# Reordering TensorE's and ScalarE's work around q's rows in a decoder layer: a unit of shifted scores for three filler products, values ahead of q's transposes

## Chip, cores and metric

The kernel runs on one core of a Trainium2 chip. The metric is device microseconds of one execution, as the median of several runs. A profiled execution of its own gives the trace.

## The reference

One decoder layer on x of 8 batches x 256 positions x 256 features, pre-norm, with three parts, each added to x:

```python
def retention(X, W_Q, W_K, W_V):              # on layernorm(x)
    Q, K, V = X @ W_Q, X @ W_K, X @ W_V
    A = einsum('btc,bsc->bts', Q, K) * D      # D[t, s] = 0.99 ** (t - s) for t >= s, else 0
    return swapaxes(A @ V, -2, -1).reshape(B, T, C)

def cross_attention(query, ctx):              # on layernorm(x); 16 heads of 16
    Q, K, V = heads(query @ wq.T), heads(ctx @ wk.T), heads(ctx @ wv.T)
    Q, K = rope(Q), rope(K)
    scores = einsum('bhqd,bhkd->bhqk', Q, K) / sqrt(16)      # causal
    return merge(softmax(scores) @ V) @ wo_w.T + wo_b

def ffn(x):                                   # on layernorm(x); 8 experts, the best 2 per token
    w, idx = top_k(softmax(x @ gate_w), 2);  w = w / w.sum(-1)
    return sum(w_e * ((silu(x @ w1[e]) * (x @ w3[e])) @ w2[e]) for e in idx)
```

## The kernel before

There are two parts. The first, some 300 us, does retention, cross attention and the routing for one batch after the other; the second runs the experts over 39 slots of 128 tokens. The change lies in the first.

The first part is a software pipeline of three stages. Each engine has its own program, and in each a function `body(s1, s2, s3, s0)` issues one pass: the batch `s1` in the first stage (retention, then the rows k, v and q of the attention), the batch before it, `s2`, in the second (scores, maxima, exponentials, weighted values), and the one before that, `s3`, in the third (projection, gate, routing). `s0` is the batch whose statistics are taken ahead. `stages` runs ten passes: pass 1 has no `s2`, passes 9 and 10 have no `s1`; passes 3 to 6 are two trips of a loop of two passes. Between engines only semaphores set the order; on an engine the order is as written out by hand.

TensorE (PE) writes to eight banks of its accumulation memory. Steps of the first stage take three banks in turn (`FIRST`), those of the second two double banks in turn (`SECOND`), and `unit` makes a step wait until what stood in its bank two or three steps before has been read. So the unit `e3` of the shifted scores waits for the exponential of `e1`, and `pv0` and `pv1`, the two halves of the weighted values, for the exponentials 4 and 5.

Around the change the steps of a pass are these:

- `scores` (L778) needs the copies of both halves of the split transposes of q (`qst0_sb`, `qst1_sb`); its first call stands right behind the context's transposes (`ctxT`) at the head of the pass. What it gives serves for the rows' maxima alone, which are transposed (`mT`).
- `shifted_scores` (L797), six units, gives scores less maxima. ScalarE (ACT) takes the exponential of each (`exp`, L506), GpSimd (POOL) sets masked entries to zero (`mask`, L336).
- `transposes("x1nT", ..., 6, "x1n")` (L719) first issues six products of a constant matrix that nobody reads (L723), then waits for the normalised rows `x1n` of VectorE (DVE), and transposes them (L728). ACT copies the result out (L492, `xnT`), and PE makes q's rows of it (`rows`, L737).
- DVE rotates q (`rotate`, L1195 to L1199), ACT rounds it to 16 bits (`round_turned`, L517), DVE takes the remainder (`remainder`, L1205, semaphore `q_lo`), PE transposes both (`split_pairs`, L774, `qst0` and `qst1`), ACT copies them out (`copy_pairs`, L524, tile `QS`).
- `weighted_values` (L825) is called for each half of the heads; a half needs three masked units. ACT copies each half out (`pv_s`).
- `places` counts tokens per expert ahead of each token; DVE adds the experts' bases (L1267), and PE waits for that as the last thing in a pass.

Of the kernel before, what the change touches and what calls it, by code (L numbers as in the profile page):

```python
# [18 lines left out]
B, T, D = 8, 256, 256  # L19
# [78 lines left out]
def build(nc, x, ctx, pos, w_q, w_k, w_v, wq, wk, wv, wo, wo_b, gate_w, w1, w3, w2, out):  # L98
# [3 lines left out]
    with ExitStack() as stack:  # L102
# [376 lines left out]
        def _(act):  # L479
# [9 lines left out]
            def copy_out(step, bt, dst, width, done):  # L489

                act.wait_ge(S[step + "_ps"], bt.c)
                nc.scalar.activation(dst, place(step, bt.par)[:, 0:width], ACT.Copy).then_inc(S[done], 1)  # L492
# [44 lines left out]
            def body(s1, s2, s3, s0):  # L537
                if s1:
                    copy_out("ctxT", s1, flat(ctxT[s1.par][:]), KB * T, "ctxT_sb")

                    act.wait_ge(S["vc_ps"], s1.c)
                    if isinstance(s1.b, int):
                        act.wait_ge(S["vones"], 2)
                    nc.scalar.activation(vone[s1.par][:, :, 0:DK], place("vc", s1.par).rearrange("p (h d) -> p h d", d=DK),
                                         ACT.Copy).then_inc(S["vone"], 1)
                    copy_out("xnT", s1, flat(xnT[s1.par][:]), KB * T, "xnT_sb")
                if s3:
                    copy_out("atT", s3, flat(atT[:]), KB * T, "atT_sb")
                if s1:
                    if s1.first:  # L550
                        for at in range(2):
                            act.wait_ge(S["g_in_ps"], at + 1)
                            nc.scalar.activation(est[at][:, 0:KB * D], banks[4 + at], ACT.Copy).then_inc(S["g_in_sb"], 1)
                        act.wait_ge(S["g_ps"], 1)
                        nc.scalar.activation(wmat["WQ"][:].rearrange("p k d -> p (k d)"), banks[6], ACT.Copy).then_inc(S["g_sb"], 1)
                if s3 and not s2:

                    act.wait_ge(S["pv1_ps"], B)
                    for part, ready in enumerate(("w1_ready", "w3_ready")):
                        act.wait_ge(S[ready], 2 * 16)  # L560
                        round_weights(wsplit[:, 2 * WSIZE + part * KB * F:2 * WSIZE + (part + 1) * KB * F], part)
                if s1:
                    round_turned(s1, "k")
                    copy_out("qT", s1, flat(qT[s1.par][:]), KB * T, "qT_sb")
                    copy_out("v", s1, flat(v[s1.par][:]), TB * D, "v_sb")
                if s2:
                    act.wait_ge(S["mT_ps"], s2.c)
                    nc.scalar.activation(mT[:], place("mT", s2.par)[:, 0:T // 2].bitcast(BF16), ACT.Copy).then_inc(S["mT_sb"], 1)
                if s1:
                    copy_pairs(s1, "kst0", KS)  # L570
                    copy_pairs(s1, "kst1", KS)
                    if s1.first:
                        first_expert(0)
                        first_expert(1)
                if s3:

                    act.wait_ge(S["x2"], s3.c)
                    dst = out[s3.b:s3.b + 1] if isinstance(s3.b, int) else out[bass.ds(s3.b, 1)]
                    act.dma_start(dst.rearrange("a (j p) d -> p (a j) d", p=P), x2[:]).then_inc(S["stored"], 16)
                    copy_out("x2nT", s3, flat(x2nT[:]), KB * T, "x2nT_sb")  # L580
                if s2:
                    exp(s2, 0)
                    exp(s2, 1)
                    exp(s2, 2)
                if s1:
                    copy_out("x1nT", s1, flat(xnT[s1.par][:]), KB * T, "x1nT_sb")
                    if s1.first:
                        first_expert(2)
                if s2:
                    exp(s2, 3)  # L590
                if s3:
                    act.wait_ge(S["dl"], s3.c)
                    nc.scalar.activation(ex[:], dl[:], ACT.Exp).then_inc(S["ex"], 1)
                if s2:
                    exp(s2, 4)
                if s1:
                    round_turned(s1, "q")
                if s2:
                    exp(s2, 5)
                if s2:  # L600
                    copy_out("pv0", s2, pv[0][:], 2 * T, "pv0_sb")
                if s1:
                    copy_pairs(s1, "qst0", QS)
                    copy_pairs(s1, "qst1", QS)
                if s2:
                    copy_out("pv1", s2, pv[1][:], 2 * T, "pv1_sb")

            stages(act, body)

# [74 lines left out]
        def _(pe):  # L684
# [216 lines left out]
            def body(s1, s2, s3, s0):  # L901
                if s1:
                    pe.wait_ge(in_ready[s1.par], s1.loads)
                    transposes("ctxT", s1, cin[s1.par])
                if s2:
                    if s2.first:

                        pe.wait_ge(S["consts"], 1)
                    for name in ("kst0_sb", "kst1_sb", "qst0_sb", "qst1_sb"):
                        pe.wait_ge(S[name], s2.c)  # L910
                    scores(s2, 0)
                if s3:
                    weighted_rows(s3, 0)
                if s1:
                    pe.wait_ge(S["ctxT_sb"], s1.c)
                    rows("k", s1, ctxT[s1.par], wmat["wkT"])
                if s2:
                    scores(s2, 1)
                if s3:
                    weighted_rows(s3, 1)  # L920
                if s1:
                    rows("vc", s1, ctxT[s1.par], wmat["wvT"])
                    pe.wait_ge(S["xn"], s1.c)
                    transposes("xnT", s1, xn[s1.par])
                if s2:
                    scores(s2, 2)
                if s3:
                    attention_transposed(s3)
                if s1:

                    pe.wait_ge(S["xnT_sb"], s1.c)
                    if s1.first:
                        scores_weight()
                    columns("qT", s1, wmat["WQ"], xnT[s1.par])
                if s2:
                    scores(s2, 3)
                if s3:
                    pe.wait_ge(S["atT_sb"], s3.c)
                    rows("proj", s3, atT, wmat["woT"])
                if s2:  # L940
                    scores(s2, 4)
                if s1:
                    rows("v", s1, xnT[s1.par], wmat["WV"])
                if s2:
                    scores(s2, 5)
                if s1:
                    retention_scores(s1)
                if s2:
                    maxima_transposed(s2)
                if s1:  # L950
                    pe.wait_ge(S["k_lo"], s1.c)
                    split_pairs("kst0", s1)
                    split_pairs("kst1", s1)
                    retention(s1)
                if s3:
                    pe.wait_ge(S["x2n"], s3.c)
                    transposes("x2nT", s3, x2n)
                if s2:
                    pe.wait_ge(S["mT_sb"], s2.c)
                    shifted_scores(s2, 0)  # L960
                if s2:
                    shifted_scores(s2, 1)
                if s3:
                    gate_logits(s3)
                if s2:
                    shifted_scores(s2, 2)
                if s1:
                    if s1.first:
                        pe.wait_ge(S["consts"], 1)
                    transposes("x1nT", s1, xn[s1.par], 6, "x1n")  # L970
                if s2:
                    shifted_scores(s2, 3)
                if s1:
                    pe.wait_ge(S["x1nT_sb"], s1.c)
                    rows("q", s1, xnT[s1.par], wmat["wqT"])
                if s2:
                    shifted_scores(s2, 4)
                    shifted_scores(s2, 5)
                    weighted_values(s2, 0)
                if s3:  # L980
                    places(s3)
                if s1:
                    pe.wait_ge(S["q_lo"], s1.c)
                    split_pairs("qst0", s1)
                    split_pairs("qst1", s1)
                if s2:
                    weighted_values(s2, 1)
                if s3:

                    pe.wait_ge(S["base"], s3.c)  # L990

            stages(pe, body)


# [507 lines left out]
```

## Time and profile before

| | |
|---|---|
| median of 3 runs | 719.25 us (716.34 to 721.15) |
| profiled execution | 719.29 us, of which the span from the first to the last instruction is 717.7 us |
| PE matmuls busy | 619.5 us, 86% of the span |
| DVE, ACT, POOL busy | 423.2, 288.8, 222.7 us |
| mean granted clock of PE | 0.949 of full |

Busy time is the time in which an engine executes an instruction; a stretch in which an engine waits for a semaphore is put down to the instruction that released it. Matmuls are pipelined, so the duration of one of them overlaps the next; the distance between starts is what a matmul costs. PE's granted clock is given as a share of 2.4 GHz, with 1.00 and 0.50 as its two levels.

### The profile page before, as it was taken

Reading aid. Unit: us, or ns where it says so; the run is one execution under the profiler, and the core shown is the slowest. Engines: PE = TensorE matmul, PEld = TensorE weight load, DVE = VectorE, ACT = ScalarE, POOL = GpSimd, SP = SyncE. Lnnn points to the kernel's source line nnn. Section 1 sums busy time; section 2 is a strip of 40 time slices with the busy share of each in tenths; the row PEclk is TensorE's granted clock in tenths of the full one; section 3 lists DMA queues with packets and bytes.
Section 4 is the critical chain, followed back from the end, with each engine's and each line's share of the span. In section 5 each row is a group of like instructions: output and inputs, shape, how many; then the busy total and the mean of one; then the engine's idle time right before and its main releaser. Section 6 shows DMA issues by size and latency. Waiting matters only on the chain.

```text
span 717.7 us, 19246 instructions
## 1 busy us (share of the span) xinstructions
PE 619.5 (86%) x7344; PEld 512.0 (71%) x7345; DVE 423.2 (59%) x817; ACT 288.8 (40%) x346; POOL 222.7 (31%) x268
## 2 busy tenths in 40 slices
PE   4779898989899989773288989989899999999993
PEld 3556666666666666442288979989898898999982
DVE  7376688777877887745434644636445364644340
ACT  2536545454545454342142524425243252522320
POOL 5021234343435343443302222322322323122222
PEclk9979999999999999976599999999999999999997
DMA  8301010101033000001423432524325243122110
GB/s 263 119 0 31 2 45 31 46 30 44 30 120 129 16 32 16 31 16 44 152 103 85 140 89 35 187 37 139 90 37 185 37 143 88 25 33 32 29 35 0
DMA packets 32217, 49.24 MB, mean 69 GB/s; under 512 B 4304, under 2 KB 25680, under 8 KB 32176
## 3 DMA queue, kind: packets, MB, share of 16 engines
q1 hardware_dynamic: 20192, 31.87, 13.1%
q0 software_dynamic: 9232, 14.19, 9.7%
q10 hardware_dynamic: 2752, 2.63, 1.1%
q8 instruction: 26, 0.43, 0.2%
q14 instruction: 15, 0.12, 0.1%
HBM read 36.93 MB, written 12.67 MB: 69 GB/s over the span
## 4 chain that ended last, share of the span: by engine, by line
PE 58%; DVE 12%; DMA 11%; issue 8%; ACT 5%; POOL 2%; DVEq 1%; POOLq 1%; ACTq 1%; SPq 0%
PE psum L1021 17%; PE psum L737 9%; PE psum L1032 9%; DMA out_dram<-x,meta 8%; PE psum L793 2%; DMA xrec<-xs 2%; PE psum L788 2%; PE psum L746 2%; PE psum L774 2%; PE psum L728 2%; PE psum L825 2%; PE psum L862 1%; ACT wsplit L530 1%; DVE split L1205 1%; ACT split L517 1%
## 5 line engine op out<-in xcount | busy, mean ns | idle before, releaser
L1021 PE MATMUL psum<-v,wsplit 128*128 128x128 f16 x2496 | 146.2, 221 | 2.6 <-issue 2.6
L1021 PEld LDWEIGHTS psum<-v,wsplit 128*128 128x128 f16 x2496 | 143.6, 99 | 4.1 <-issue 3.1
L1419 DVE TENSOR_TENSOR est<-psum,est 128x1024 f32<-128x1024 f32 x39 | 47.7, 1223 | 111.9 <-PE psum L1021 111.7
L450 POOL DMA_INDIRECT out_dram<-x,meta x39 | 70.7, 1813 | 111.7 <-DVE x L1460 98.2
L621 ACT ACTIVATE est<-psum 128x1024 f32<-128x1024 f32 x39 | 39.9, 1023 | 106.6 <-PE psum L1021 106.6
L1032 PE MATMUL psum<-wsplit,KS 128*128 128x256 f16 x624 | 74.0, 276 | 5.8 <-issue 2.8
L1021 PE MATMUL psum<-xn,wsplit 128*128 128x128 f16 x1248 | 71.8, 219 | 2.0 <-issue 1.9
L1021 PEld LDWEIGHTS psum<-xn,wsplit 128*128 128x128 f16 x1248 | 70.1, 98 | 4.3 <-issue 4.1
L1032 PEld LDWEIGHTS psum<-wsplit,KS 128*128 128x128 f16 x624 | 60.4, 99 | 16.6 <-issue 9.3
L444 POOL DMA_DIRECT2D xrec<-xs x41 | 23.6, 576 | 155.3 <-issue 151.7
L1277 DVE SCALAR_TENSOR_TENSOR wsplit<-raw_w,wsplit 128x2048 f32 (+1 forms) x24 | 54.4, 2291 | 23.9 <-ACT wsplit L530 19.4
L1218 DVE TENSOR_REDUCE m<-psum 128x4 bf16<-128x1024 f32 (+1 forms) x48 | 58.3, 1218 | 7.0 <-PE psum L793 6.9
L336 POOL TENSOR_SCALAR_AFFINE_SELECT wsplit<-wsplit 128x512 f32<-128x512 f32 (+1 forms) x48 | 39.7, 834 | 50.2 <-ACT wsplit L506 50.2
L506 ACT ACTIVATE wsplit<-psum 128x1024 f32<-128x1024 f32 x48 | 48.1, 1019 | 12.3 <-PE psum L810 11.4
L628 ACT ACTIVATE KS<-est 128x1024 f16<-128x1024 f32 x26 | 27.4, 1054 | 62.0 <-DVE est L1419 62.0
L530 ACT ACTIVATE wsplit<-raw_w 128x2048 f32 (+1 forms) x24 | 44.9, 1905 | 10.7 <-PE psum L1032 8.2
L1423 DVE TENSOR_TENSOR KS<-est,KS 128x1024 f16<-128x1024 f32 x26 | 31.8, 1224 | 23.6 <-ACT KS L628 23.6
L376 POOL TENSOR_SCALAR ve<-ag 128x2 f32<-128x2 f32 x24 | 7.2, 299 | 121.3 <-DVE ag L1177 121.3
L424 POOL DMA_INDIRECT xs<-rec,dest_i x32 | 33.3, 1042 | 22.0 <-DVE dest_i L1270 14.7
L1032 PE MATMUL psum<-wsplit,QS 128*128 128x256 f16 x312 | 37.9, 280 | 2.5 <-issue 1.2
L1032 PEld LDWEIGHTS psum<-wsplit,QS 128*128 128x128 f16 x312 | 30.7, 101 | 8.5 <-issue 4.1
L1003 PE MATMUL psum<-ident,xrec 128*128 128x128 f32 x80 | 16.6, 291 | 22.6 <-DMA xrec<-xs 20.9
(215 smaller groups left out, 982.8 us busy)
## 6 DMA issues: line engine op xcount, KB each, us to landing
raw_w<-in_L_ffn_w_dram SPq DMA_DIRECT2D x24, 1024.0 KB, 5.6
xrec<-xs POOLq DMA_DIRECT2D x42, 130.0 KB, 2.4
cin<-in_ctx_dram SPq DMA_DIRECT2D x8, 256.0 KB, 2.8
xin<-in_x_dram SPq DMA_DIRECT2D x8, 256.0 KB, 3.0
out_dram<-x ACTq DMA_DIRECT2D x8, 256.0 KB, 2.1
out_dram<-x,meta POOLq DMA_INDIRECT x39, 3.8
xs<-padrec ACTq DMA_DIRECT2D x4, 130.0 KB, 2.6
xs<-padrec SPq DMA_DIRECT2D x4, 130.0 KB, 2.9
```

Of the source, the lines that this page charges most:

```text
L336: return nc.gpsimd.affine_select(out=t, in_=t, pattern=pattern, compare_op=op, fill=fill, base=base_, channel_multiplier=cm)
L424: pool.indirect_dma_start(out=xs, out_offset=bass.IndirectOffsetOnAxis(ap=dest_i[s3.par][:, col:col + 1], axis=0), in_=rec[c][s3.par][:, j ...
L450: pool.indirect_dma_start(out=out_rows, out_offset=bass.IndirectOffsetOnAxis(ap=meta[k % UNROLL][:, 0:1].bitcast(U32), axis=0), in_=yw[k % ...
L506: nc.scalar.activation(dst, src, ACT.Exp, scale=SCALE).then_inc(exp_ready[u], 1)
L530: nc.scalar.activation(dst, raw_w[:, at], ACT.Copy, scale=WSCALE).then_inc(S["up_hi" if part < UP_PARTS else "down_hi"], 1)
L621: nc.scalar.activation(su[:], ring[2 * k % TURNS][:, :], ACT.Silu, scale=1.0 / WSCALE).then_inc(S["su"], 1)
L737: last = nc.tensor.matmul(r[:, j * D:(j + 1) * D], lhs[:, k, j * P:(j + 1) * P], w[:, k, :], start=(k == 0), stop=(k == KB - 1))
L1021: last = nc.tensor.matmul(r[:, f * P:(f + 1) * P], w, rows_[:, kb, :], start=(kb == 0 and n == 0), stop=(kb == KB - 1 and n == 2))
L1032: last = nc.tensor.matmul(ring[3][:, BANK:BANK + D], rows_[:, f, :], w, start=(f == 0 and n == 0), stop=(f == FB - 1 and n == 2))
L1218: V.tensor_reduce(dst, place(f"s{u}", bt.par).rearrange("p (o i k) -> p o i k", o=2, k=nk), AX.X, ALU.max).then_inc(S["m"], 1)
L1277: V.scalar_tensor_tensor(lo, raw_w[:, at], WSCALE, hi, ALU.mult, ALU.subtract).then_inc(S["up_split" if part < UP_PARTS else "down_split"], 1)
L1419: V.tensor_tensor(h[:], ring[(2 * k + 1) % TURNS][:, :], su[:], ALU.mult).then_inc(S["h"], 1)
```

## The change

On PE, unit 3 of the shifted scores moves from behind the transposes of the normalised rows to a place ahead of them, right behind unit 2; the filler products ahead of these transposes are three in the place of six; and the second half of the weighted values moves from behind q's split transposes to a place ahead of them, and of the wait for their input. On ACT, exponential 5 moves ahead of the rounding of q, and the copy of the second half of the values ahead of the two copies of q's split transposes.

```diff
                 if s2:
                     exp(s2, 4)
+                if s2:
+                    exp(s2, 5)
                 if s1:
                     round_turned(s1, "q")
                 if s2:
-                    exp(s2, 5)
-                if s2:
                     copy_out("pv0", s2, pv[0][:], 2 * T, "pv0_sb")
+                if s2:
+                    copy_out("pv1", s2, pv[1][:], 2 * T, "pv1_sb")
                 if s1:
                     copy_pairs(s1, "qst0", QS)
                     copy_pairs(s1, "qst1", QS)
-                if s2:
-                    copy_out("pv1", s2, pv[1][:], 2 * T, "pv1_sb")
...
                 if s2:
                     shifted_scores(s2, 2)
+                    shifted_scores(s2, 3)
                 if s1:
                     if s1.first:
                         pe.wait_ge(S["consts"], 1)
-                    transposes("x1nT", s1, xn[s1.par], 6, "x1n")
-                if s2:
-                    shifted_scores(s2, 3)
+                    transposes("x1nT", s1, xn[s1.par], 3, "x1n")
                 if s1:
                     pe.wait_ge(S["x1nT_sb"], s1.c)
                     rows("q", s1, xnT[s1.par], wmat["wqT"])
...
                 if s3:
                     places(s3)
+                if s2:
+                    weighted_values(s2, 1)
                 if s1:
                     pe.wait_ge(S["q_lo"], s1.c)
                     split_pairs("qst0", s1)
                     split_pairs("qst1", s1)
-                if s2:
-                    weighted_values(s2, 1)
                 if s3:
 
                     pe.wait_ge(S["base"], s3.c)
```

## Rows read from the trace of the kernel before

**Rows 1.** Busy time of the engines per pass, from one transposition of the context to the next

```profile
core 0: us, PE busy (x) PEld busy (x) DVE busy (x) ACT busy (x) POOL busy (x), PEclk, DMA share, GB/s
151.62:187.31 35.69, 32.69 (x319) 23.40 (x319) 28.60 (x65) 17.98 (x24) 13.83 (x20) 1.00 0.11 37
187.31:223.28 35.97, 34.26 (x323) 24.02 (x320) 28.41 (x65) 17.98 (x24) 14.57 (x20) 0.95 0.36 124
```

**Rows 2.** Timeline of TensorE, pass 5 (start us, us, engine, line, operation)

```profile
173.71 0.40 PE L805 MATMUL psum<-QS,KS 64*128 64x128 f16 x8
...
174.37 1.47 PE L723 MATMUL psum<-future,ident_b 128*128 128x512 bf16 x6
...
175.68 0.60 PE L728 MATMUL psum<-ident,xn 128*128 128x128 f32 x4
...
176.96 1.99 PE L737 MATMUL psum<-wqT,xnT 128*128 128x256 f32 x8
...
180.82 1.51 PE L825 MATMUL psum<-wsplit,vone 128*32 128x256 f32 x32 [0.55 <-ACT wsplit L506]
...
184.68 1.07 PE L774 MATMUL psum<-ident_h,split 128*128 128x128 f16 x16 [2.20 <-DVE split L1205]
...
185.88 1.51 PE L825 MATMUL psum<-wsplit,vone 128*32 128x256 f32 x32
...
187.90 0.40 PE L788 MATMUL psum<-KS,QS 64*128 64x128 f16 x8
```

**Rows 3.** Timeline of ACT, DVE and POOL in the same pass

```profile
172.27 1.94 ACT L506 ACTIVATE wsplit<-psum 128x1024 f32<-128x1024 f32 x2
...
176.31 0.60 ACT L492 ACTIVATE xnT<-psum 128x512 f32<-128x512 f32 x1 [0.81 <-PE psum L728]
...
179.65 1.02 ACT L506 ACTIVATE wsplit<-psum 128x1024 f32<-128x1024 f32 x1 [0.20 <-PE psum L810]
...
180.80 0.63 POOL L336 TENSOR_SCALAR_AFFINE_SELECT wsplit<-wsplit 128x512 f32<-128x512 f32 x1 [2.05 <-ACT wsplit L506]
...
181.59 0.69 DVE L1199 TENSOR_TENSOR turned<-turned,rot 128x512 f32<-128x512 f32 x1
...
182.31 1.06 ACT L517 ACTIVATE split<-turned 128x1024 f16<-128x1024 f32 x1 [1.64 <-DVE turned L1199]
...
183.40 1.22 DVE L1205 TENSOR_TENSOR split<-turned,split 128x1024 f16<-128x1024 f32 x1 [1.12 <-ACT split L517]
...
184.41 1.17 POOL L336 TENSOR_SCALAR_AFFINE_SELECT wsplit<-wsplit 128x1024 f32<-128x1024 f32 x1 [2.97 <-ACT wsplit L506]
...
185.34 1.94 ACT L524 ACTIVATE QS<-psum 128x1024 f16<-128x1024 f16 x2 [0.57 <-PE psum L774]
...
186.33 0.16 DVE L1267 TENSOR_TENSOR base<-base,psum 128x8 f32<-128x8 f32 x1
```

**Rows 4.** PE and its granted clock in one microsecond of pass 6

```profile
core 0: us, PE busy (x), PEclk, DMA share, GB/s
211.00:212.00 1.00, 1.00 (x4) 0.50 0.62 217
```

**Rows 5.** Timeline of TensorE, pass 6

```profile
210.06 2.54 PE L723 MATMUL psum<-future,ident_b 128*128 128x512 bf16 x6
...
214.18 1.99 PE L737 MATMUL psum<-wqT,xnT 128*128 128x256 f32 x8
...
223.87 0.40 PE L788 MATMUL psum<-KS,QS 64*128 64x128 f16 x8
```

**Rows 6.** Timeline of TensorE, pass 2, and the first scores after it

```profile
67.09 0.40 PE L805 MATMUL psum<-QS,KS 64*128 64x128 f16 x8 [1.23 <-ACT wsplit L506]
...
70.39 1.99 PE L737 MATMUL psum<-wqT,xnT 128*128 128x256 f32 x8
...
80.11 0.40 PE L788 MATMUL psum<-KS,QS 64*128 64x128 f16 x8
```

**Rows 7.** TensorE in one microsecond of pass 1, columns as in rows 4

```profile
33.00:34.00 1.00, 0.00 (x0) 1.00 0.70 241
```

**Rows 8.** Timeline of DVE and POOL, pass 4

```profile
145.65 0.69 DVE L1199 TENSOR_TENSOR turned<-turned,rot 128x512 f32<-128x512 f32 x1
...
146.06 0.77 POOL L336 TENSOR_SCALAR_AFFINE_SELECT wsplit<-wsplit 128x512 f32<-128x512 f32 x1 [1.94 <-ACT wsplit L506]
```

More of the change, by code:

```diff
@@ L598, in body @@
                 if s2:
-                    exp(s2, 5)
+                    copy_out("pv0", s2, pv[0][:], 2 * T, "pv0_sb")
                 if s2:
-                    copy_out("pv0", s2, pv[0][:], 2 * T, "pv0_sb")
+                    copy_out("pv1", s2, pv[1][:], 2 * T, "pv1_sb")
                 if s1:
```

## The prediction

> **What bounds the kernel now.** I read the summary of the run, then the busy time per pass, then the order of TensorE (PE) in one pass at full clock and in one where the clock falls, and last the other engines around the places that the diff touches. A pass is one trip of the staged body, from one transposition of the context to the next. The change touches the seven passes that hold both a batch in its first stage and one in its second; I number them 2 to 8. Pass 1 has no second stage, passes 9 and 10 have no first, and the experts' slots, over half of the span, are not touched.
>
> In a pass PE is busy 32.7 of 35.69 us at full clock, and 34.3 of 35.97 us where the granted clock averages 0.95 [rows 1]. So PE's order is the bound, apart from a few holes. The hole to look at is the one ahead of q's split transposes: 2.20 us in the full-clock pass, waiting for VectorE's (DVE) remainder [rows 2]. DVE's remainder follows ScalarE's (ACT) rounding, which follows DVE's rotation [rows 3]. Three of the seven passes (4, 6 and 8) are of the other kind: inside the six products nobody reads the granted clock falls from 1.00 to 0.50, that is from 2.4 to 1.2 GHz [rows 4]. The products stretch from 1.47 to 2.54 us, and q's rows start 4.12 us after the first of them (210.06 to 214.18) in the place of 2.59 (174.37 to 176.96) [rows 2, 5]. The whole pass is only 0.28 us longer, since the hole ahead of q's split transposes takes up the rest.
>
> **The change, part by part.**
>
> *Three products out, one unit of scores in their place.* A unit takes 0.66 us, as unit 2 from its first matmul to the products behind it; six products take 1.31 us from the first to the transposes behind them, so three take 0.65 [rows 2]. The stretch ahead of the transposes of the normalised rows is thus as long as before, and the transposes still start as the rows come ready. Unit 3 no longer stands behind the transposes, where it cost nothing either: q's rows start at 176.96 because ACT's copy (176.31, 0.60 us) ends at 176.91 [rows 2, 3]. PE now stands idle there for the 0.65 us. Worth zero in a pass at full clock. Unit 3 needs the exponentials of unit 1 out of its bank: they end at 172.27 + 1.94 = 174.21, and unit 3 would start at 174.37, so no wait, with 0.16 us to spare. In pass 2 the exponentials are late: unit 2 itself waits 1.23 us for the first of them [rows 6]. The second comes 0.97 us behind the first (1.94 us for two), unit 2 lasts 0.66, so unit 3 waits 0.3 us. That costs 0.3 us once. In pass 1 there are no scores, just three products fewer, and PE sits idle there afterwards for the rows anyway [rows 7]: zero.
>
> *Exponential 5 ahead of q's rounding.* At full clock ACT runs exponential 4 from 179.65, and 5 could follow at once, both over by 179.65 + 1.94 = 181.59. The rotation ends at 182.28, so the rounding starts at 182.31 as before, and the remainder still ends at 184.62 [rows 3]: zero. Queued behind exponential 5 on ACT are the rounding and through it DVE's remainder; where the clock fell, the rotation is over before the exponentials are, and the rounding is about 0.5 us late. The next step shows that this is hidden.
>
> *Second half of the values ahead of q's split transposes.* It needs mask 5 of GpSimd (POOL): 0.13 us from an exponential to its mask as for mask 4, 1.17 us of mask, 0.15 us to PE as from exponential 4 to the first half of the values, 1.43 us of values [rows 2, 3]. At full clock: 181.59 + 0.13 + 1.17 + 0.15 + 1.43 = 184.47, just under the 184.68 at which q's split transposes start today. The mask now meets DVE's last addition of the rotation (181.59 to 182.28), 0.56 us of overlap that was not there before. The nearest row is mask 4 in a pass where it meets the same addition: 0.77 us in the place of 0.63, with 0.28 us of overlap [rows 3, 8], so half of the overlap is lost. I take 0.28 us (bounds 0 and 0.56): values end at 184.75, transposes start at 184.80 (bounds 184.68 and 185.08).
>
> The Trainium skill's page "SBUF — State Buffer", section "Who interferes with whom", says more: a VectorE instruction with two SBUF inputs and a GpSimd instruction that reads SBUF share a port as an exclusive lock, and the second one blocks until the first is through. By that the overlap is lost whole; the row of mask 4 shows half of that.
>
> *What the hole turns into.* The scores of the next pass wait for both copies of q's split transposes. Today 1.43 us of values (185.88 to the pass's end at 187.31) lie between the transposes and the next pass and cover these copies: transposes at 184.68, copies from 185.34 for 1.94 us, over at 187.28, scores at 187.90 [rows 1 to 3]. Now nothing but the context's transposes (0.59 us, 187.31 to 187.90) lies there. Copies end 2.60 us after the transposes start; with 0.1 us to PE the scores start at 184.80 + 2.70 = 187.50. A gain of 0.40 us (0.12 to 0.52), not of the 2.20 us that the hole shows. The copy of the second half of the values goes ahead of these two on ACT; it starts at about 184.85, lasts 0.6 us and is out by 185.46, when the first copy is ready: zero, with nothing to spare. PE's last wait, for the bases, was covered too; the bases end 186.49, 1.87 us after the remainder, and then the context's transposes give 187.2 at the earliest, 0.3 us under the copies [rows 3]: zero.
>
> *The same where the clock fell.* Counted from the start of q's rows: exponential 4 at 2.69, both over at 4.63, mask 5 to 5.93, values 6.08 to 7.51, transposes 7.56, copies to 10.16, scores at 10.26. Today it is 223.87 − 214.18 = 9.69 [rows 5]. So 0.57 us is lost. Today six products run slowed; three slowed products and a unit partly slowed may start q's rows a little sooner, for which I take 0.1 us (bounds 0 and 0.2, an estimate: the transposes that follow are slowed as before): +0.47. Pass 2, which has no third stage and whose rotation is never late on DVE, is of this kind as well: 80.11 − 70.39 = 9.72 today [rows 6], so +0.54, and +0.3 from above: +0.84.
>
> *Sum.* +0.84 (pass 2) + 3 × 0.47 − 3 × 0.40 = +1.05 us, against the profiled execution's 719.29 us (span 717.7 and 1.6 around it, 0.04 above the median of the three runs, so no correction): **720.3 us**. With the bounds of the full-clock passes (gains of 0.52 and 0.12) 720.0 to 721.2, with those of the slowed ones 0.3 us more to either side.
>
> **What the trace doesn't fix: the clock.** The clock falls after a stretch of x2n's transposes, three units of scores and the gate's small matmuls. The change makes it four units and only three products behind them, and then a pause of 0.65 us. Each further pass with a fall turns −0.40 into 0.28 + 0.47, so +1.15 us; each pass fewer, −1.15. Today it is three of seven; the edit gives no reason for fewer and some for more.
>
> **The rivals.**
> 1. *The clock falls in every pass.* For: less dense work in the stretch. Against: four passes with the same stretch ride it out today, and unit 3 is work too. Place: from unit 2 to q's rows; it decides from the first pass over three. With four more falls, pass 2's at 1.0: 720.3 + 3 × 1.15 + 1.0 = 724.8, slower than before.
> 2. *Fewer falls.* The times at which passes meet a fall may move with the new length of a pass. None at all: 720.3 − 3.45 = 716.9.
> 3. *The second half of the values fills the hole for nothing.* Then the scores would start after transposes (1.17) and context (0.59): 186.44 in the place of 187.90, −1.46 in three passes, 9.32 − 9.69 − 0.1, about −0.5, in three, and about 0 in pass 2: 713.4. For: the hole is there. Against: the wait for both copies stands in the code ahead of these scores.
> 4. *Mask 5 stands still for the whole addition.* Gain of 0.12 in the three full-clock passes: 721.2. In a mechanism of this kernel: GpSimd's mask and VectorE's addition of two SBUF tiles start within 0.13 us. This is the rule of the page named above.
> 5. *Two falls a pass.* The stretch from the end of the values to the next rows of k would hold transposes, scores and about 1.2 us of pause; if the clock fell there too, at most 1.7 us a pass, 12 in all: 724.8 + 12 = 737. Against: today's hole of 2.20 us, followed by 1.07 us of transposes, brings no fall: that pass has a mean clock of 1.00 [rows 1, 2].
>
> **How the numbers follow.** Forecast 0.50; rival 1 (five to seven falls) 0.20; rival 2 0.12; rival 4 0.10; rival 3 0.05; rival 5 0.03. Predicted 720.3 us, range 716.3 to 724.8: from no falls to falls everywhere, with the forecast and the held mask inside, and rivals 3 and 5 outside. About 1% (7.2 us) is what a measurement of this kernel tells from no change; only rival 5 crosses it, and in the other direction only something unseen: faster 0.02, same 0.95, slower 0.03.
>
> **What would show it.** Right: no hole of 2 us ahead of q's split transposes, values starting about 6.1 us after q's rows, and in its place a wait of 0.2 to 1 us ahead of the first scores of a pass, put down to ACT's copies of QS; about 0.65 us idle ahead of q's rows; pass lengths of 35.3 us at full clock and 36.4 where it falls. Wrong: passes shorter by over 1 us (rival 3), mean clock of the passes 0.95 or less in more than four of seven (rival 1), or the bases ending last ahead of a pass.

## The result and the profile after

The changed kernel takes 727.49 us (median of four executions, 722.70 to 731.31) against 718.83 us before (four, 716.34 to 721.15): a ratio of 1.012, 95% interval 1.0071 to 1.017. The forecast was 720.3 us with a range to 724.8, so the prediction was wrong: the measured time lies 7.2 us above the forecast and 2.7 us above the end of its range. The profiled execution took 730.23 us (span 728.6) and its TensorE ran at a mean granted clock of 0.930, against 719.29 us and 0.949 before.

Where the time went is seen by cutting both spans at the same two places: the first scores after pass 1 and those after pass 8.

| profiled execution | us | head | passes 2 to 8 | pass 9 to the end |
|---|---|---|---|---|
| before | 719.29 | 47.45 | 247.41 | 422.84 |
| after | 730.23 | 46.83 | 259.88 | 421.89 |

The passes that the change touches grew by 12.47 us, and all other parts together shrank by 1.5. The busy time of TensorE (PE) in the seven passes after, each from its first scores to the next pass's (start and end, length, PE busy, granted clock, DMA):

```profile
core 0: us, PE busy (x), PEclk, DMA share, GB/s
46.83:80.27 33.44, 28.62 (x282) 0.97 0.06 17
80.27:118.13 37.86, 34.70 (x316) 0.91 0.07 22
118.13:156.15 38.02, 34.96 (x316) 0.91 0.10 36
156.15:194.22 38.07, 34.80 (x317) 0.91 0.10 35
194.22:230.85 36.63, 33.39 (x317) 0.95 0.37 122
230.85:268.77 37.92, 34.75 (x317) 0.91 0.07 22
268.77:306.71 37.94, 34.33 (x313) 0.91 0.06 22
```

Cut the same way, the passes before are 32.66, 35.89, 36.21, 35.69, 35.97, 35.48 and 35.51 us. Now no pass from 3 to 8 is at full clock, and in five of the six the mean is 0.91, a level that no pass from 2 to 8 had before (0.95, 0.96 or 1.00). Pass 5 on PE:

```profile
178.31 0.39 PE L805 MATMUL psum<-QS,KS 64*128 64x256 f16 x4
179.08 1.46 PE L723 MATMUL psum<-future,ident_b 128*128 128x512 bf16 x3
180.33 1.06 PE L728 MATMUL psum<-ident,xn 128*128 128x128 f32 x4
182.08 3.72 PE L737 MATMUL psum<-wqT,xnT 128*128 128x256 f32 x8 [0.69 <-ACT xnT L492]
...
189.93 1.51 PE L825 MATMUL psum<-wsplit,vone 128*32 128x256 f32 x32 [0.61 <-POOL wsplit L336]
191.37 1.07 PE L774 MATMUL psum<-ident_h,split 128*128 128x128 f16 x16
...
194.22 0.40 PE L788 MATMUL psum<-KS,QS 64*128 64x128 f16 x8 [1.34 <-ACT QS L524]
```

and its granted clock in some single microseconds, columns as in the first fence:

```profile
core 0: us, PE busy (x), PEclk, DMA share, GB/s
178.00:179.00 1.00, 1.00 (x18) 0.89 0.83 290
179.00:180.00 1.00, 1.00 (x5) 0.50 0.00 0
181.00:182.00 1.00, 0.39 (x2) 0.50 0.00 0
184.00:185.00 1.00, 1.00 (x4) 0.50 0.00 0
185.00:186.00 1.00, 1.00 (x7) 0.70 0.00 0
186.00:187.00 1.00, 1.00 (x24) 1.00 0.00 0
```

This is the pass to read against passes 5 and 6 of the kernel before [rows 2, 5]. The clock goes to 1.2 GHz around the start of the products, as in the passes that fell before. The fall does not follow an idle stretch of PE: from the pass's first scores to the fall the longest is 0.08 us. There, the low spell was over when q's rows started, at 214.18; two more microseconds of that pass 6 of the kernel before (columns as in the first fence; the spell is already on in [rows 4]):

```profile
213.00:214.00 1.00, 1.00 (x11) 0.64 0.94 356
214.00:215.00 1.00, 1.00 (x8) 1.00 0.96 340
```

A mean of 0.64 means 0.72 us at half clock, so the spell, which began at about 210.3, ended at about 213.7, after 3.4 us. Now it lasts 6.8 us, from 178.8 to 185.6, and q's rows lie in it but for their last 0.2 us: 3.72 us in the place of 1.99. All that follows (rotation, rounding, remainder, second half of the values, copies) hangs on these rows. So q's rows to the next scores take 12.14 us here, against 10.94 before.

The rest of the change does nearly what was worked out. It shows where the low spell doesn't reach q's rows, here in pass 2 and pass 6 on PE:

```profile
69.90 1.99 PE L737 MATMUL psum<-wqT,xnT 128*128 128x256 f32 x8 [0.69 <-ACT xnT L492]
...
80.27 0.40 PE L788 MATMUL psum<-KS,QS 64*128 64x128 f16 x8 [1.32 <-ACT QS L524]
...
220.46 1.99 PE L737 MATMUL psum<-wqT,xnT 128*128 128x256 f32 x8 [0.69 <-ACT xnT L492]
...
226.56 1.51 PE L825 MATMUL psum<-wsplit,vone 128*32 128x256 f32 x32 [0.58 <-POOL wsplit L336]
...
230.85 0.40 PE L788 MATMUL psum<-KS,QS 64*128 64x128 f16 x8 [1.34 <-ACT QS L524]
```

Pause of 0.69 us ahead of the rows (0.65 forecast), values 6.10 us after them (6.08), no hole ahead of the split transposes, and a wait for ScalarE's (ACT) copies of QS ahead of the next scores, which start 10.39 us after q's rows (10.26 forecast, 9.69 before [rows 5]). That wait is 1.34 us, more than the 0.2 to 1 us that was named as its sign.

In the ratios disturbed runs are left out, while the medians take in all executions, so the two can differ by some tenths of a per cent.

### The profile page after: what moved, and what is told of

Its sections match the earlier page's. It is cut to its first block, busy times and chain, and to the rows that moved or that the text cites. A ratio compares the mean times of both kernels' runs of the same rounds, so it can differ in the third digit from the quotient of the medians.

```text
span 728.6 us, 19198 instructions
## 1 busy us (share of the span) xinstructions
PE 625.0 (86%) x7320; PEld 517.2 (71%) x7321; DVE 419.5 (58%) x817; ACT 286.5 (39%) x346; POOL 226.5 (31%) x268
## 4 chain that ended last, share of the span: by engine, by line
PE 61%; DMA 10%; issue 9%; ACT 8%; DVE 5%; POOL 2%; POOLq 1%; DVEq 1%; ACTq 1%; SPq 0%
PE psum L1020 17%; PE psum L737 11%; PE psum L1031 9%; DMA out_dram<-x,meta 7%; PE psum L793 2%; PE psum L825 2%; PE psum L788 2%; PE psum L728 2%; PE psum L746 2%; DMA xrec<-xs 2%; ACT QS L524 2%; PE psum L805 2%; ACT wsplit L530 2%; PE psum L810 2%; ACT wsplit L506 2%
## 5 line engine op out<-in xcount | busy, mean ns | idle before, releaser
L1020 PE MATMUL psum<-v,wsplit 128*128 128x128 f16 x2496 | 147.8, 222 | 3.2 <-issue 3.2
L1020 PEld LDWEIGHTS psum<-v,wsplit 128*128 128x128 f16 x2496 | 145.2, 100 | 4.8 <-issue 3.9
L1031 PE MATMUL psum<-wsplit,KS 128*128 128x256 f16 x624 | 72.4, 273 | 4.8 <-issue 2.2
L376 POOL TENSOR_SCALAR ve<-ag 128x2 f32<-128x2 f32 x24 | 13.0, 541 | 128.5 <-DVE ag L1176 128.5
```

What stands on the lines that cost most here:

```text
L1020: last = nc.tensor.matmul(r[:, f * P:(f + 1) * P], w, rows_[:, kb, :], start=(kb == 0 and n == 0), stop=(kb == KB - 1 and n == 2))
L1031: last = nc.tensor.matmul(ring[3][:, BANK:BANK + D], rows_[:, f, :], w, start=(f == 0 and n == 0), stop=(f == FB - 1 and n == 2))
```

## The experiments

Two theories stood against each other. The first: the clock alone makes the loss, by way of the stretch from unit 2 to q's rows (fewer products, then a pause). The second: the moved values make it, by way of ACT's copies and the masks of GpSimd (POOL). In the expectations, which stand as they were recorded, theory A blames the missing products, B the pause ahead of q's rows and C the moved values (e1 to e4); theory P says that work in the pause would end the spell, Q that only the work ahead of the fall decides (e5 to e9). In the diffs, `fill_products(step, bt, n)` is a new helper that issues n of the products nobody reads into a unit of the accumulation memory (PSUM); the products of the parameter in `transposes` are those in front of the rows' transposes. Each run's passes 2 to 8, as in the table above, stand beside its ratio to the kernel before.

| run | profiled us | head | passes 2 to 8 | pass 9 to the end | median | ratio (95%) |
|---|---|---|---|---|---|---|
| e1 after, six products | 727.88 | 48.62 | 257.63 | 420.05 | 731.00 | 1.0161 (1.0112 to 1.0209) |
| e2 before, three products | 724.13 | 50.83 | 251.47 | 420.20 | 724.40 | 1.0058 (1.0030 to 1.0085) |
| e3 values moved alone | 722.48 | 49.36 | 250.09 | 421.45 | 724.29 | 1.0048 (1.0014 to 1.0081) |
| e4 unit and three products alone | 725.63 | 49.33 | 254.77 | 419.90 | 725.59 | 1.0083 (1.0054 to 1.0112) |
| e5 after, products in the pause | 721.71 | 49.10 | 249.33 | 421.67 | 723.58 | 1.0062 (1.0032 to 1.0091) |
| e6 after, products early | 725.38 | 48.35 | 251.30 | 424.15 | 726.26 | 1.0061 (1.0023 to 1.0099) |
| e7 after, both | 725.10 | 51.06 | 250.79 | 421.55 | 723.27 | 1.0043 (1.0013 to 1.0072) |
| e8 before, three of six early | 721.93 | 47.31 | 248.36 | 424.73 | 726.69 | 1.0063 (1.0024 to 1.0101) |
| e9 e4, products in the pause | 723.22 | 50.47 | 247.60 | 423.53 | 720.22 | 1.0032 (1.0006 to 1.0059) |
| e10 before, unchanged | 716.47 | 46.79 | 247.26 | 420.85 | 720.98 | 1.0023 (0.9992 to 1.0054) |
| e11 after, unchanged | 728.54 | 49.41 | 256.56 | 420.93 | 727.15 | 1.0102 (1.0047 to 1.0156) |
| e12 context into the hole | 716.60 | 47.75 | 245.80 | 421.45 | 718.49 | 1.0014 (0.9977 to 1.0050) |

Read e10 first: the same kernel against itself comes out at 1.0023, so ratios a few tenths of a per cent apart tell nothing from each other. The head moves by 4 us between profiles and the stretch from pass 9 by 5 (2.6 us in the head of the changed kernel, e11, and 2.0 behind pass 8 of the kernel before, e10, with the same code), so the passes carry the argument.

The passes come from one profiled execution of each version, but the mean granted clock of the whole kernel is on record for every execution. Over the executions that the ratios count, its median is 0.948 for the kernel before and 0.937 for the changed one (0.942 in e11). It is about as low in e1, e2 and e4 (0.940, 0.934, 0.935) and back or nearly so in e5 and e9 (0.944, 0.947); in e3, e6 and e7 it is not lower than before (0.948, 0.948, 0.951).

**The two parts apart: e3 and e4.**

```diff
 e3, against before: unit 3 and six products stay as they were
+                    weighted_values(s2, 1)   (ahead of q's split transposes)
-                    weighted_values(s2, 1)   (behind them; exponential 5 and the copy moved alike)
 e4, against before: the values stay as they were
+                    shifted_scores(s2, 3)    (right behind unit 2)
-                    transposes("x1nT", s1, xn[s1.par], 6, "x1n")
+                    transposes("x1nT", s1, xn[s1.par], 3, "x1n")
```

> Only the second half of the values, its copy and exponential 5 moved; unit 3 and six products as before. Theories A and B: clock as before (3 falls, 2 to 4), time by the prediction's own terms -0.4 in passes at full clock, +0.5 where it falls, +0.5 in pass 2: 719 to 721 us, with a wait of about 0.8 to 1.3 us ahead of the first scores of a pass. Theory C (this wait is the loss, 1.3 us in each of seven passes): 726 to 729 us.

> Only unit 3 moved ahead and three products left; values, copy and exponential 5 as before. Theories A and B: falls in 5 to 7 passes as in the changed kernel, most of them through q's rows, 724 to 730 us. Theory C: 718 to 720 us.

By the passes each part costs something, and 1.0048 × 1.0083 = 1.013 is about what they cost together (1.012). The unit with three products is the dearer: +7.4 us in the passes, with long low spells in passes 5 to 8, and 725.59 us as theories A and B expected.

The moved values (e3) cost 2.7 us in the passes, with fewer falls, not more: two, in passes 5 and 7. These are 0.95 and 1.27 us longer, pass 2 0.59, and pass 3, at full clock, 1.34 (last section); passes 4, 6 and 8, which no longer fall, are 0.35 to 0.66 shorter. The time, 724.29 us, is in the range of neither theory. So the moved values are the smaller part of the loss.

**Which of the two edits in front of the rows: e1 and e2.**

```diff
 e1, against after
-                    transposes("x1nT", s1, xn[s1.par], 3, "x1n")
+                    transposes("x1nT", s1, xn[s1.par], 6, "x1n")
 e2, against before
-                    transposes("x1nT", s1, xn[s1.par], 6, "x1n")
+                    transposes("x1nT", s1, xn[s1.par], 3, "x1n")
```

> The changed kernel with six filler products in the place of three, unit 3 ahead of them. Theory A (the three missing products let the clock fall in nearly every pass and stay low through q's rows): falls in 2 to 4 of passes 2 to 8, none that lasts through q's rows. The products now end 0.65 us after the rows are there, so the time is 719.3 + 1.5 (pass 2) + 3 x 1.1 (passes with a fall) + 3 x 0.25 = about 725 us, 722 to 726. Theory B (the pause ahead of q's rows, where unit 3 stood, lets the clock fall): falls as in the changed kernel, 727 to 732 us.

> The kernel before with three products in the place of six and nothing else. Theory A: falls in 5 to 7 of the passes 2 to 8, most of them low through q's rows, 723 to 728 us. Theory B: unit 3 still fills the pause, so falls in 3 or 4 passes, 719 to 721 us. Theory C (the order of the values costs the time): no change, 719 us.

PE in e1, pass 5, and in e2, pass 5:

```profile
179.98 2.74 PE L723 MATMUL psum<-future,ident_b 128*128 128x512 bf16 x6
182.51 0.96 PE L728 MATMUL psum<-ident,xn 128*128 128x128 f32 x4
184.15 1.99 PE L737 MATMUL psum<-wqT,xnT 128*128 128x256 f32 x8 [0.69 <-ACT xnT L492]
```

```profile
179.81 1.31 PE L723 MATMUL psum<-future,ident_b 128*128 128x512 bf16 x3
...
183.12 3.78 PE L737 MATMUL psum<-wqT,xnT 128*128 128x256 f32 x8
```

With six products (e1) the clock falls in each of passes 3 to 8, but the spell is short everywhere (179.8 to 183.2 here) and q's rows run at 2.4 GHz. But they start 27.04 us after the pass's first scores (157.11) in the place of after's 25.93 (156.15 to 182.08), behind three slowed products more, and 10.38 us later come the next scores: 37.42 us, hardly better than after's 38.07, so e1 did not give the time back (731.00 us, in theory B's range; theory A's 722 to 726 us and 2 to 4 falls missed, though q's rows are at full clock as it said). With three products and unit 3 left behind the transposes (e2), the clock falls in five passes (2, 3, 5, 6 and 7), and long spells come in passes 5 to 7, with no unit 3 ahead; 724.40 us, as theory A expected. So with fewer products the spell goes on through q's rows, and with unit 3 ahead and the pause behind it a spell comes in every pass from 3 to 8. That the pause alone does not bring it, e6 shows below.

**Is it the pause: e5 and e9.**

```diff
 e5, against after; e9, against e4
+                if s2:
+                    fill_products("e4", s2, 3)
                 if s1:
                     pe.wait_ge(S["x1nT_sb"], s1.c)
```

> The changed kernel with three more products behind the transposes of the normalised rows, in the pause of 0.7 us ahead of q's rows. Theory P (the pause keeps the clock low once it has fallen, so that q's rows run at half clock): falls in 5 or 6 passes, but q's rows at full clock; six passes of some 36.6 us, so the passes lose some 5 us against the kernel before in the place of 12.5: 722 to 725 us. Theory Q (what lies ahead of the fall alone decides, the pause does not): q's rows still at half clock in most passes, 727 to 731 us.

> Unit 3 moved ahead and three products left there, as in the changed kernel, but three more products in the pause ahead of q's rows, and the values in their old order. Theory P (dense work in the pause is what the clock lacks, and the values' order costs the rest): clock as in the kernel before, 718.5 to 721 us; the difference to the changed kernel with the pause filled is the values' order, 2 to 4 us. Theory Q (the stretch of four units decides): as with unit 3 moved alone, 724 to 728 us.

Three products in the pause ahead of q's rows and nothing else: PE in e5, pass 5, and its passes 3 to 8 (columns as in the first fence of the result).

```profile
177.66 1.33 PE L723 MATMUL psum<-future,ident_b 128*128 128x512 bf16 x3
...
179.63 1.49 PE L735 MATMUL psum<-future,ident_b 128*128 128x512 bf16 x3
180.91 2.06 PE L742 MATMUL psum<-wqT,xnT 128*128 128x256 f32 x8
```

```profile
82.63:119.18 36.55, 33.97 (x320) 0.95 0.07 23
119.18:154.85 35.67, 32.85 (x320) 1.00 0.12 38
154.85:191.36 36.51, 33.96 (x319) 0.95 0.10 36
191.36:226.95 35.59, 32.71 (x319) 1.00 0.39 125
226.95:263.34 36.39, 33.91 (x319) 0.95 0.07 23
263.34:298.43 35.09, 32.11 (x316) 1.00 0.07 24
```

Every second pass falls, three of six as before, and each spell is short (3.4 us; in pass 3 it still covers the first 1.4 us of q's rows, in pass 5 0.3). Passes 2 to 8 take 249.33 us: 10.55 of after's 12.47 us are gone. The same addition to e4 (e9) brings the passes to 247.60, 0.2 above before, with short falls in passes 2, 4, 6 and 8. Both times (723.58 and 720.22 us) lie where theory P expected them; e5 has fewer falls than its 5 or 6, e9 one more than before. These additions leave the moved values and ACT's copies as they are, so what they give back is the clock's. The whole times say it less sharply than the passes: from 1.012 to 1.0062 and from 1.0083 to 1.0032, with intervals that overlap a little. The timed losses that are left, 0.62% (4.5 us) in e5 and 0.32% (2.3 us) in e9, are 2 to 3 us more than the passes show (+1.9 and +0.2); e10 has such a remainder too, 0.23% with passes 0.15 us shorter, so it need not come from the edits.

**Products elsewhere in the stretch: e6, e7, e8.**

```diff
 e6, against after; e7: this and e5's; e8, against before with three products
+                    fill_products("e2", s2, 3)
                     shifted_scores(s2, 2)
```

> The changed kernel with three more products between the gate's matmuls and unit 2, in the middle of the stretch of four units. Theory Q: dense work inside the stretch keeps the clock up, falls in 0 to 2 of six passes; the rows are transposed 0.65 us later, which costs in pass 2 and little elsewhere: 719 to 722 us. Theory P: falls as often as in the changed kernel and most of them through q's rows, plus 0.65 us a pass: 729 to 734 us.

> The changed kernel with three more products ahead of unit 2 and three more in the pause. Both theories: no or few falls, 718.5 to 722 us; what is left over the kernel before is the move of the values and 0.65 us of products a pass. If it stays above 725, the clock is not the cause of the loss.

> The kernel before, with three of its six products taken to a place between the gate's matmuls and unit 2; nothing else. Theory Q: falls in 0 to 2 passes in the place of three, 716.5 to 719 us, the same as before or 2 us less. Theory P: falls like the kernel before with three products, 722 to 726 us.

Three products ahead of unit 2 (e6) leave a fall in pass 2 alone, a long one; passes 3 to 8 run at full clock with the pause as it was, so the falls came out as theory Q had it. But the added products lie on the path, and the passes take 35.73 to 35.97 us against 35.09 to 35.67 in e5's full-clock ones: 726.26 us, over Q's 719 to 722. Three more in the pause (e7) change little: short falls in passes 2 and 5, 250.79 us, and 723.27 us in all, just over the 722 expected. In e8 the products only change place, and two of its three low spells come behind the hole ahead of q's split transposes (148.5 to 152.0 and 257.8 to 261.2), where the kernel before has none; e2 and e4 show one such spell each (118.5 to 122 in e2). So the number and the place of these products set whether and where the clock falls: work ahead of the fall can keep it away (e6), and work behind it goes with a short spell (e5, e9). The ratios of e6 and e7 (0.61% and 0.43%, 4.4 and 3.1 us) go with their passes (3.9 and 3.4 us over before). e8's (0.63%, 4.5 us) doesn't go with its 0.95 us; its 726.69 us fits neither theory with three low spells. One profile shows one of executions that spread from 718.68 to 730.14, and this stays open.

**How firm is one profile: e10 and e11.** Both kernels once more, with no edit.

> The kernel before, once more, with a second profile. Theory P: three falls of some 3.4 us in passes 3 to 8, none through q's rows; passes 2 to 8 take 247 to 249 us; 718 to 720 us. If passes 2 to 8 differ by over 3 us from the first profile, single profiles say little.

> The changed kernel, once more, with a second profile. Theory P: falls in 5 or 6 of passes 3 to 8, most of them through q's rows; passes 2 to 8 take 256 to 260 us; 726 to 729 us.

e10's pass lengths are those of before within 0.15 us, with falls in the same passes 4, 6 and 8. e11 has four falls in passes 3 to 8, one fewer than expected; all four are long, and two passes have none. Its passes 5 to 7, columns as before:

```profile
158.87:196.94 38.07, 34.80 (x316) 0.91 0.10 35
196.94:232.53 35.59, 32.07 (x316) 1.00 0.37 125
232.53:268.01 35.48, 31.90 (x316) 1.00 0.07 24
```

This prices a fall in one and the same code. Pass 6 is 36.63 us with a short fall (first fence of the result) and 35.59 without: 1.04 us. Pass 7 is 37.92 us with a long one and 35.48 without: 2.44 us. These prices, an estimate from one pair of passes each, account for the loss: e5's +1.9 us for the change with three short falls, 3 × 1.04 for three falls more and 5 × 1.40 (2.44 − 1.04) for the five long ones come to 12.0 of after's 12.47 us; for e11, 1.9 + 1.04 + 4 × 1.40 = 8.5 of 9.15. Passes 2 to 8 of e11 take 256.56 us, and the timed ratio is 1.0102.

**A use of the hole that doesn't touch q's stretch: e12.**

```diff
 e12, against before
+                if s0:
+                    pe.wait_ge(in_ready[s0.par], s0.loads)
+                    transposes("ctxT", s0, cin[s0.par])   (the next batch's)
                 if s1:
                     pe.wait_ge(S["q_lo"], s1.c)
                     split_pairs("qst0", s1)
```

(and at the head of a pass only for the first batch)

> The kernel before, with the next batch's context transposes (0.59 us) taken from the head of the next pass into the hole ahead of q's split transposes, where nothing behind them is late for it; the second half of the values stays behind and covers the copies. Theory P: the hole takes them for nothing, the first scores start as the copies end: 0.4 to 0.5 us a pass, 715.5 to 717.5 us, if the clock falls as often as before. Rival: these transposes only move the wait to the copies and the bases, or the clock falls after the hole: 719 to 722 us.

```profile
186.12 1.07 PE L774 MATMUL psum<-ident_h,split 128*128 128x128 f16 x16 [1.70 <-DVE split L1208]
...
188.97 0.40 PE L788 MATMUL psum<-KS,QS 64*128 64x128 f16 x8 [0.19 <-ACT QS L524]
```

The transposes lie in the hole, which shrinks from 2.20 us [rows 2] to 1.70, and the next scores wait 0.19. Passes 2 to 8 are the shortest of all, 245.80 us, but 1.6 us is not measurable in the whole (0.9977 to 1.0050; 718.49 us, between the two ranges). The 1.6 us is also not the hole alone: the clock falls in pass 2 here and in none of passes 3 to 8. Pass 2 is 2.3 us longer, passes 4, 6 and 8, without their falls, 0.7 to 1.3 shorter. What compares like with like is passes 3, 5 and 7, at full clock in both: 0.33 us shorter each (0.4 to 0.5 expected). No version here beats the kernel before by more than a measurement can tell.

## Why the prediction was wrong

The step that failed is the one headed "What the trace doesn't fix: the clock". It took three falls in seven passes as before, and priced each further one at 1.15 us. The clock now falls in all six of passes 3 to 8 (four in e11), and the price is about right for a short spell: 1.04 us. In five of the six (all four in e11) it goes on through q's rows and costs 2.44, a case that the sum had no term for. Rival 1 named the mechanism and its place, and its sign came (mean clock 0.95 or less in six of the seven passes), but it was priced at the short fall, which is why its 724.8 us fell short of the 727.49 measured.

A row gave a hint: in the passes that fell before, q's rows started only 0.1 to 0.5 us after the low spell ended (213.7 to 214.18 in pass 6). The pause of 0.65 us and the three products less were worked out as worth zero because at full clock nothing waits for them, and what a longer spell would run into was not priced. Nearness alone would have cost little: a spell of 3.4 us from 178.8 would have ended at 182.2, 0.1 us into the rows of pass 5. What costs is that it lasts 6.8. That the products and their place decide this is shown by e5 and e9, which put work back in the pause alone, by e2, where three products fewer are enough for long spells, and by e1, where six keep them short. Why a spell goes on or ends is not shown.

The other steps, by their own numbers:
- Unit 3 in the place of three products: at the same time as forecast, pause 0.69 us (0.65). Pass 2, with the clock as before: +0.78 us (+0.84).
- The hole into a wait for ACT's copies: it came, with 1.34 us in the pass with a short fall, where q's rows to the scores took 10.39 us (10.26). The 0.13 us lie behind the split transposes: from their start to the scores 2.85 us (2.70). At full clock 10.82, 10.83 and 10.41 us in e5 against 11.14, 10.94 and 10.80 before: a gain of 0.1 to 0.4 (0.40; bounds 0.12 to 0.52). In e11 the full-clock passes 6 and 7 gain nothing against full-clock passes 5 and 7 before (35.59 and 35.48 against 35.69 and 35.48).
- The passes with a short fall: +0.34, +0.54 and +0.88 in e5, paired in order with those of before (+0.47). In e5, where three passes fall as was forecast, the whole came to 249.33 − 247.41 = +1.9 us against +1.05; its three products in the pause are in that.
- Mask 5 held by the addition of VectorE (DVE): 0.28 us was taken, with a bound of 0.56. In e5's pass 4 the mask takes 1.54 us in the place of 1.17 [rows 3], 0.37 more, of an overlap of 0.59. So rival 4 (the whole overlap is lost) is out for this mask, and half was a little low. That e3's additions could be late in turn (last section) was not foreseen; in the changed kernel itself it did not happen, with the addition at 0.69 us in each of passes 2 to 8 in both profiles.
- Rival 3 (the hole filled for nothing) is out: the scores wait for the copies in every pass. Rival 5 (a second fall behind the values) did not come in the changed kernel, whose low spells all lie ahead of or in q's rows; its ground against it, that the hole brings no fall, holds for the kernel before but not for e2, e4 and e8. Rival 2 (fewer falls) did not come either.

## What to carry to other kernels

Where the granted clock already falls in some passes, read what stands behind the low spell: after a move that costs nothing at full clock the spell can last longer, here 6.8 us in the place of 3.4, and take in the next long group of matmuls, and then its whole chain is late. Work that nobody reads can be carrying the clock, so before it is taken out, or a pause is left, price a fall with the following group at half clock, and for all passes. One part at a time, with the pause filled as a control, tells the clock from the waits.

## What the runs showed of the hardware

DVE's additions and POOL's masks hold each other up here, and the one that starts second is the one that takes longer. In pass 3 of e3 (clock 1.00 throughout, but 37.23 us long, 1.3 over before), in order of time:

```profile
112.12 1.09 POOL L336 TENSOR_SCALAR_AFFINE_SELECT wsplit<-wsplit 128x1024 f32<-128x1024 f32 x1 [0.28 <-ACT wsplit L506]
112.22 1.52 DVE L1199 TENSOR_TENSOR turned<-turned,rot 128x512 f32<-128x512 f32 x1
114.59 1.26 POOL L413 TENSOR_TENSOR x<-x,bias 128x512 f32<-128x512 f32 x1
114.87 2.06 DVE L1205 TENSOR_TENSOR split<-turned,split 128x1024 f16<-128x1024 f32 x1 [1.12 <-ACT split L517]
116.99 1.07 PE L774 MATMUL psum<-ident_h,split 128*128 128x128 f16 x16 [2.02 <-DVE split L1205]
```

Mask 5 started 0.10 us ahead of the addition, and the addition took 1.52 us in the place of 0.69; POOL's own addition started 0.28 us ahead of the remainder, and that took 2.06 in the place of 1.22 [rows 3]. Both are on q's chain, and a hole ahead of the split transposes is back, 2.02 us. In the next pass the order was the other one, and the mask paid:

```profile
149.16 0.69 DVE L1199 TENSOR_TENSOR turned<-turned,rot 128x512 f32<-128x512 f32 x1
149.35 1.45 POOL L336 TENSOR_SCALAR_AFFINE_SELECT wsplit<-wsplit 128x1024 f32<-128x1024 f32 x1 [0.28 <-ACT wsplit L506]
```

The mask took 1.45 us in the place of 1.17. The Trainium skill's page "SBUF — State Buffer", section "Who interferes with whom", says that the order of issue decides who blocks; these rows agree. By the rule as the prediction gives it, the whole overlap would be lost; measured, it is less: 0.28 of 0.50 us here, 0.83 of 0.99 in the addition above. The forecast had only the second order, which is the cheap one: a mask that is late costs POOL 0.28 us, an addition that is late puts 0.83 us on q's chain.
